# Idle-time products on TensorE, and a ring emptied by two engines, in a four-layer attention and expert kernel

**Profile.** How to read it: one execution, slowest core, us unless ns; L and a number is a source line. 1 busy time by engine, 2 the same in 40 slices (tenths; PEclk the granted TensorE clock), 3 DMA queues, 4 the chain that set the end, 5 groups by cost and what they waited for, 6 DMA issues and landing times. The chain is left out here.

```text
span 952.1 us, 16308 instructions
## 1 busy us (share of the span) xinstructions
PE 691.4 (73%) x5714; PEld 379.4 (40%) x5714; DVE 678.3 (71%) x1929; ACT 431.2 (45%) x656; POOL 364.5 (38%) x540
## 2 busy tenths in 40 slices
PE   5888999989999899989976433887327771178870
PEld 3543444334334434434414322554226660045540
DVE  5997999989999899988924678453156678865430
ACT  3715777766777577766773220222214430012220
POOL 6853222222222322222221003787643050067865
PEclk9957999999999999989989556899867796579996
DMA  4631111121112201121005551344230051014432
GB/s 111 218 114 35 35 40 42 54 78 35 47 47 71 70 29 43 43 90 36 13 13 158 179 173 42 67 89 73 26 96 1 1 155 55 0 40 73 92 53 22
DMA packets 64722, 63.29 MB, mean 66 GB/s; under 512 B 7291, under 2 KB 53381, under 8 KB 64645
## 3 DMA queue, kind: packets, MB, share of 16 engines
q1 hardware_dynamic: 53380, 53.89, 17.8%
q0 software_dynamic: 11264, 8.40, 6.6%
HBM read 35.40 MB, written 26.48 MB: 65 GB/s over the span
## 5 line engine op out<-in xcount | busy, mean ns | idle before, releaser
L882 DVE TENSOR_REDUCE blockmax<-ps 128x4 f32<-128x512 f32 x576 | 359.7, 683 | 42.5 <-PE ps L1433 20.8
L1253 ACT ACTIVATE probs<-ps 128x1024 f32<-128x1024 f32 (+3 forms) x384 | 292.1, 809 | 139.8 <-PE ps L1469 133.5
L1433 PE MATMUL ps<-ka,qa 48*128 48x256 bf16 (+3 forms) x960 | 202.1, 307 | 15.0 <-DVE blockmax L882 10.4
L574 POOL TENSOR_SCALAR_AFFINE_SELECT probs<-probs 128x512 f32<-128x512 f32 x128 | 81.0, 634 | 275.2 <-ACT probs L1253 275.2
L1485 PE MATMUL ps<-probs,vaug 128*32 128x512 f32 (+3 forms) x1536 | 168.5, 511 | 10.4 <-ACT probs L1253 6.4
L1469 PE MATMUL ps<-qa,ka 51*128 51x512 bf16 (+3 forms) x768 | 152.0, 338 | 1.7 <-ACT probs L1253 1.4
L745 POOL DMA_INDIRECT probs<-xn_dram,idx x64 | 62.2, 971 | 144.2 <-issue 85.2
L1469 PEld LDWEIGHTS ps<-qa,ka 51*128 51x128 bf16 x768 | 47.1, 94 | 135.1 <-ACT probs L1253 106.3
L1437 PE MATMUL ps<-halves_cut,halves_id 64*128 64x128 bf16 x512 | 98.9, 226 | 0.0
L1433 PEld LDWEIGHTS ps<-ka,qa 48*128 48x128 bf16 x960 | 82.3, 97 | 35.9 <-DVE blockmax L882 31.5
L1439 PE MATMUL ps<-halves_cut,halves_id 64*128 64x64 bf16 x512 | 87.8, 194 | 0.0
(11 more groups left out here) (256 smaller groups left out, 1033.6 us busy)
## 6 DMA issues: line engine op xcount, KB each, us to landing
o_dram<-osum SPq DMA_DIRECT2D x16, 256.0 KB, 2.0
xn_dram<-probs SPq DMA_DIRECT2D x16, 256.0 KB, 2.7
qa<-q_dram SPq DMA_DIRECT2D x32, 96.0 KB
ka<-k_dram SPq DMA_DIRECT2D x32, 96.0 KB
V<-wp_dram SPq DMA_DIRECT2D x8, 384.0 KB, 3.1
AO<-wp_dram SPq DMA_DIRECT2D x8, 384.0 KB, 3.2
X<-in_L_attn_a_x_dram SPq DMA_DIRECT2D x4, 512.0 KB, 7.0
qa<-q_dram SPq DMA_DIRECT2D x32, 64.0 KB
```

The costliest lines, as they stand in the source:

```text
L574: return gp.affine_select(out=out, in_=out, pattern=pattern, base=base, channel_multiplier=mult, compare_op=op, fill=fill)
L882: dve.tensor_reduce(blockmax[c][:, maxima_at(c, n):maxima_at(c, n) + 4], bank.rearrange("p (k c) -> p k c", k=4), AX.X, ALU.max).then_inc( ...
L1253: act.activation(probs[t % NP][:, 2 * pr:2 * pr + 2, off:512], ps[:, 2 * pr:2 * pr + 2, off:512], ACT.Exp, scale=SCALE).then_inc(exp_ok, 1)
L1433: ins = pe.matmul(bank[:, at * P:(at + k) * P], qa[par][mine, jp, qb * P:(qb + 1) * P], ka[par][mine, jp, kb * P:(kb + k) * P], start=True ...
```

**Starting point.**

- Median of 3 executions: 960.45 us (956.06 to 960.54)
- The profiled execution: 953.85 us, span 952.1 us
- Busy share of the span: TensorE 73%, VectorE 71%, ScalarE 45%, GpSimd 38%
- VectorE's block maxima (L882): 359.7 us, 576 of 683 ns
- Mask products of 128 columns (L1437): 98.9 us, 512 of 226 ns
- Mask products of 64 columns (L1439): 87.8 us, 512 of 194 ns
- Granted TensorE clock, whole run: 0.871

**Task.**

```python
x = x + attn_a(layernorm(x))   # causal, 16 heads of 8 channels, softmax, output product
x = x + ffn(layernorm(x))      # 8 experts, each takes its 512 best tokens (top_k), silu gate, scatter-add
x = x + attn_b(layernorm(x))   # attention between channels: scores summed over the 1024 tokens,
                               # q and k normalised per head, softmax, output product
x = x + ffn(layernorm(x))
```

**Patch.** Two of the three kinds of ring item, the transposed maxima and the outputs of the first three sequences, are emptied by ScalarE, with a semaphore of their own (`ring_moved`); GpSimd adds the outputs to X two units' work later, and VectorE only takes the statistics. Outputs stand in units 10 and 11 instead of 2 and 3, and GpSimd's division in unit 4 instead of 0. The diagonal masks of the score banks take two products of 64 columns instead of one of 128 and one of 64. TensorE makes products that nothing reads, at the places that call `keep_busy`. The channel attention has three buffers of queries and keys instead of two, and its scores come one unit later. GpSimd's `windows()` stands ahead of the groups instead of in group 0.

```diff
-Y_AT = (2, 3)
+Y_AT = (10, 11)
+LIGHT = (0, 3, 4, 11)
+def emptied_by_scalar(item):
+    return item[0] == "m" or item[0] == "y" and item[1] < B - 1
+COUNT = {}
+for item in ITEMS:
+    COUNT[item] = 1 + sum(emptied_by_scalar(i) == emptied_by_scalar(item) for i in COUNT)
...
@@ GpSimd
+            def add_y(b):
+                for c in range(2):
+                    gp.wait_ge(y_out, 2 * b + c + 1)
+                    xs = X[:, b * KB + 4 * c:b * KB + 4 * c + 4, :].rearrange("p n c -> p (n c)")
+                    gp.tensor_tensor(xs, xs, yout[c][:], ALU.add).then_inc(y_added, 1)
...
                     if t == 0:
                         split_maxima(g, 1)
-                        if g == 0:
-                            windows()
-                        if g > 1 and g % 4 == 1:
-                            normalize_o(g // 4 - 1, 0)
-                            normalize_o(g // 4 - 1, 1)
                     if t == 4 and g + 1 < NG:
                         split_maxima(g + 1, 0)
                         reached(gp, pv_ok, NU * g)
                         stage_v(g + 1)
+                        if g > 1 and g % 4 == 1:
+                            normalize_o(g // 4 - 1, 0)
+                            normalize_o(g // 4 - 1, 1)
+                    if t == 6 and g % 4 == 2 and g > 2:
+                        add_y(g // 4 - 1)
+            windows()
             of_groups(group)
@@ VectorE
-            def max_item(bank, g, c):
-                reached(dve, m_in[c], M_IN * g)
-                dve.tensor_copy(msplit[c][:], bank[0:48, 0:64].bitcast(BF16)).then_inc(ring_free, 1)
...
+                    if t == 9 and g % 4 == 2 and g > 2:
+                        b = g // 4 - 1
+                        for c in range(2):
+                            dve.wait_ge(y_added, 2 * b + c + 1)
+                            token_stats(b * KB + 4 * c, 4)
@@ ScalarE, after the two exponentials of each unit
+            def take_out(row):
+                for item in row:
+                    if not emptied_by_scalar(item):
+                        continue
+                    number = NUMBER[item]
+                    bank = ps[:, RING + number % NRING, :]
+                    act.wait_ge(ring_full, number + 1)
+                    if item[0] == "m":
+                        g, c = item[1:]
+                        reached(act, m_in[c], M_IN * g)
+                        act.activation(msplit[c][:], bank[0:48, 0:64].bitcast(BF16), ACT.Copy).then_inc(ring_moved, 1)
+                    else:
+                        b, c = item[1:]
+                        reached(act, y_added, 2 * b + c - 1)
+                        act.activation(yout[c][:], bank, ACT.Copy).then_inc(ring_moved, 1)
+                        act.wait_ge(ring_moved, COUNT[item])
+                        act.nop().then_inc(y_out, 1)
...
@@ TensorE
+            def keep_busy(bank, times):
+                for _ in range(times):
+                    pe.matmul(ps[:, bank, :], identb[:], identb[:].rearrange("p (o n) -> p o n", o=1).broadcast_to([P, 4, P]), start=True, stop=True)
...
-                        pe.matmul(bank[:, last:last + P], halves_id[low:low + 64, 0:P], halves_cut[low:low + 64, :],
+                        pe.matmul(bank[:, last:last + 64], halves_id[low:low + 64, 0:P], halves_cut[low:low + 64, 0:64],
                                   start=False, stop=False)
-                        ins = pe.matmul(bank[:, last + 64:last + P], halves_id[low:low + 64, 64:64 + P],
-                                        halves_cut[low:low + 64, 0:64], start=False, stop=True)
+                        ins = pe.matmul(bank[:, last + 64:last + P], low_id[low:low + 64, :], low_cut[low:low + 64, :],
+                                        start=False, stop=True)
...
-            def run_items(row):
+            def run_items(row, fill=0):
                 for item in row:
                     number = NUMBER[item]
                     bank = ps[:, RING + number % NRING, :]
-                    reached(pe, ring_free, number - NRING + 1)
+                    if number >= NRING:
+                        before = ITEMS[number - NRING]
+                        pe.wait_ge(ring_moved if emptied_by_scalar(before) else ring_free, COUNT[before])
+                    keep_busy(RING + number % NRING, (6 if item[1:] == (NG - 1, 1) else 2) if item[0] == "m" else fill)
+                    fill = 0
...
+            keep_busy(RING, 12)
             pe.wait_ge(qk_in[0], QK_IN)
-            run_items(FIRST_ROW)
+            for item in FIRST_ROW:
+                run_items([item], 1)
...
-                    run_items(row[0:1])
+                    run_items(row[0:1], 1 if t in LIGHT else 0)
...
             open_scores()
+            keep_busy(0, 10)
             routed(fs[0], range(6))
             run_items(LAST_ROW)
+            keep_busy(0, 18)
             routed(fs[0], range(6, 8))
...
             open_scores()
+            pe.wait_ge(fs[0].scat, fs[0].scat_0 + 64 * E)
+            keep_busy(0, 24)
             turn_first(0)
...
-                if s > 0:
-                    channel_scores(s - 1)
+                if s > 1:
+                    channel_scores(s - 2)
             through_output(0)
+            channel_scores(2 * B - 2)
             channel_scores(2 * B - 1)
...
             from_values(1)
+            keep_busy(T2B[0], 10)
             turned(0)
```

More of the change, by code:

```diff
@@ L119 @@
 LAST_ROW = [("y", B - 1, 0), ("y", B - 1, 1)]
-NUMBER = {item: n for n, item in enumerate(FIRST_ROW + [i for rows in ROWS for row in rows for i in row] + LAST_ROW)}
+ITEMS = FIRST_ROW + [i for rows in ROWS for row in rows for i in row] + LAST_ROW
+NUMBER = {item: n for n, item in enumerate(ITEMS)}
+def emptied_by_scalar(item):
[3 more added lines that the diff above has]
+    COUNT[item] = 1 + sum(emptied_by_scalar(i) == emptied_by_scalar(item) for i in COUNT)
 TOTAL = len(NUMBER)
@@ L138, in hybrid_kernel @@
     cut_low = sb("cut_low", [P, 64], BF16)
+    low_id, low_cut = sb("low_id", [P, P], BF16), sb("low_cut", [P, 64], BF16)
     ones_row = sb("ones_row", [1, 512])
@@ L181, in hybrid_kernel @@
     aoT = [sb(f"aoT{h}", [P, 512]) for h in range(2)]
+    yout = [sb(f"yout{c}", [P, 512]) for c in range(2)]
     arena = {"V": V, "AO": AO, "p0": probs[0], "p1": probs[1], "p2": probs[2], "p3": probs[3]}
@@ L275, in hybrid_kernel @@
     taken["p0"] = 0
-    qkn = [over_a("p0", [4, 2, D]) for h in range(2)]
+    taken["p1"] = 0
+    qkn = [over_a(("p0", "p0", "p1")[i], [4, 2, D]) for i in range(3)]
     ss = [sb(f"ss{h}", [P, P]) for h in range(2)]
@@ L314, in hybrid_kernel @@
     qk_in, m_in = [sem(f"qk_in{i}") for i in range(NQ)], [sem(f"m_in{c}") for c in range(2)]
-    ring_full, ring_free = sem("ring_full"), sem("ring_free")
+    ring_full, ring_free, ring_moved, y_out, y_added = (
+        sem(n) for n in ("ring_full", "ring_free", "ring_moved", "y_out", "y_added"))
     st_full, exp_ok, cut_ok, pv_ok, v_staged = (sem(n) for n in ("st_full", "exp_ok", "cut_ok", "pv_ok", "v_staged"))
@@ L435, in load_m @@
             def load_m(g, c):
-                sp.wait_ge(ring_free, NUMBER['m', g, c] + 1)
+                sp.wait_ge(ring_moved, COUNT['m', g, c])
                 for jj in range(2):
@@ L579, in _ @@
             gp.memset(halves_cut[:, 0:64], 0.0)
-            gp.memset(halves_cut[:, 64:P], NEG)
+            gp.memset(low_id[:, 0:64], 0.0)
             gp.memset(cut_low[:], 0.0)
@@ L589, in _ @@
             link(gp.memset(cut_low[0:64], 0.0))
-            gp.tensor_tensor(halves_cut[:, 0:64], halves_cut[:, 0:64], cut_low[:], ALU.add).then_inc(gp_const, 1)
+            link(gp.tensor_tensor(halves_cut[:, 0:64], halves_cut[:, 0:64], cut_low[:], ALU.add))
+            gp.tensor_copy(low_id[:, 64:P], halves_id[:, 0:64])
+            link(gp.tensor_copy(low_cut[:], halves_cut[:, 0:64]))
+            for last in (63, 127):
+                keep(low_id[:, 0:64], [[0, 64]], -last, 1, op=ALU.not_equal, fill=1.0)
+                link(keep(low_id[:, 64:P], [[0, 64]], -last, 1, op=ALU.not_equal, fill=0.0))
+                ins = keep(low_cut[:], [[0, 64]], -last, 1, op=ALU.not_equal, fill=NEG)
+                if last == 63:
+                    link(ins)
+            ins.then_inc(gp_const, 1)
             def pads(i):
@@ L894, in row_maxima, with y_item @@
                 ins.then_inc(negmax_ok, 1)
-            def max_item(bank, g, c):
-                reached(dve, m_in[c], M_IN * g)
-                dve.tensor_copy(msplit[c][:], bank[0:48, 0:64].bitcast(BF16)).then_inc(ring_free, 1)
-            def y_item(bank, b, c, number):
+            def y_item(bank, b, c):
                 xs = X[:, b * KB + 4 * c:b * KB + 4 * c + 4, :].rearrange("p n c -> p (n c)")
                 dve.tensor_tensor(xs, xs, bank, ALU.add).then_inc(ring_free, 1)
-                dve.wait_ge(ring_free, number + 1)
+                dve.wait_ge(ring_free, COUNT["y", b, c])
                 token_stats(b * KB + 4 * c, 4)
```

(24 more changed lines are left out.)

**Outcome.** Change in run time: -1.3%.

| | before | after |
|---|---|---|
| Median | 958.25 us (955.76 to 960.54, 4 executions) | 945.13 us (944.42 to 947.14, 4 executions) |
| Ratio after to before | | 0.9867, 95% interval 0.983 to 0.9904 |
| Profiled execution | 953.85 us, span 952.1 us | 944.42 us, span 942.7 us |
| Granted TensorE clock, whole run | 0.871 | 0.909 |
| TensorE busy | 691.4 us | 723.8 us |

The account below looks back on a forecast made before the run. VectorE was taken to pace the 16 attention groups, TensorE close behind. Gains of 6, 10, 2 to 4 and 2 to 4 us, with products costing 1.8 and masks returning 1.0 us a group, summed to about 21 us: 939 us, range 924 to 953.

Parts of the forecast that it names:

- The division ahead of the first mask: Output groups: division moved to unit 4 and additions to GpSimd give 3 to 4 us in each of three groups, 10 us.
- The copies off VectorE: Attention groups: ring copies go to ScalarE, 15 groups at some 0.42 us, taking 6 us off the pacing engine VectorE.
- The price of the products in the groups: Inside a group: 8 unread products at 0.23 us cost 1.8 us, 4 in light units and 4 at the two transposes.
- still under a period of 25: Attention groups: TensorE's 23 us of a group grow to about 24, which still fits within the 25 us period.
- The narrower masks: Inside a group: narrower masks take back 32 at 0.03 us, 1.0 us, against the cost of the unread products.
- The products ahead of the first banks: Before the groups, at clock 0.50: unread products bring the clock up earlier, giving 2 to 4 us.
- The last 450 us: Last 450 us: unread products with the third buffer of queries and keys may give 2 to 4 us more.
- The way to the slower side: Products delay scores, 0.8 us net in 16 groups; slow-clock ones before first banks and channel stage cost 10: 966 us; slower 0.07.

**Why the direction was right and the gain smaller than forecast.**

The change made the kernel 1.3% faster (ratio 0.9867, 0.983 to 0.9904), 13.1 us where the prediction summed to about 21. The main cause is the place of GpSimd's division and of the outputs within a group: with these two moved alone, on the kernel before, it took 945.75 against 957.06 us (ratio 0.9868), the ratio of the whole change. The third buffer of queries and keys in the channel attention, alone, gave another 6.2 us (ratio 0.9938), and most of that was given back: the narrower masks alone, added to the moved outputs, cost 4.4 us (950.16 instead of 945.75 us, and by the kernel before on the same chip a ratio of 0.9953 instead of 0.9868, with intervals that do not overlap), and the products that nobody reads gave nothing on balance (945.92 us without all of them). That the time still fell within the forecast range of 924 to 953 us is in part luck: the 6 us of copies and the 2 to 4 us at the front did not come, and the third buffer gave 6.2 us where 2 to 4 us were put down for it and the last products together.

**The division ahead of the first mask: the mechanism was right and the sum near.** It was forecast that 2.50 us of division ahead of the causal mask of unit 0, with VectorE waiting 2.99 us behind it, cost three groups 3 to 4 us each, 10 us together. Measured: 11.3 us for moving division and outputs alone. The three output groups then took 27.95 us each; in three profiled executions with the old places they took from 29.9 to 34.4 us, so the loss differs between executions. The 3 to 4 us are two things: where the clock stayed at 1.00 in the old places, an output group and the one behind it gained only 1.8 us by the move (55.45 to 53.65 us); where it had fallen to 0.85 to 0.95, as in seven of nine such groups, they gained 3.1 to 6.2 us, and with the new places it stayed at 1.00. In the changed kernel the same pair took 55.2 us, so there its other parts took back 1.6 us. The additions, which the forecast also wanted off VectorE, may stay there: with the narrower masks and no products, at full clock, the pair took 53.11 us with copies and additions on VectorE and 53.25 us with them on ScalarE and GpSimd.

**The copies off VectorE, forecast at 6 us: wrong.** VectorE was taken to pace the groups, being busy 22.9 of 25 us, and 0.42 us of copies a group to come off the end. With the narrower masks and the copies still on VectorE a group without outputs took 25.17 us at full clock; with the copies on ScalarE too, and none of the products that nobody reads, 25.18 us. VectorE's busy time in it fell from 23.33 to 23.12 us and it waited that much longer. Busy shares over 90% on two engines did not say which of them a saving would shorten.

**The price of the products in the groups: the step that failed is "still under a period of 25".** TensorE's 23 us of work were forecast to grow to 24 and to fit in beside VectorE. They grew to 24.95, and a group without outputs with them, from 25.43 to 25.66 us. With the products of the groups taken out such a group took 25.17 us at full clock, but others dropped to a clock of 0.88 and 28.2 us, and the kernel came out at 946.26 us. The products pay for drops that the narrower masks of the same change make frequent.

**The narrower masks, forecast to take back 1.0 us a group: the wrong sign.** At full clock they save 0.27 us a group. Added to the moved outputs, they made the kernel slower, 950.16 instead of 945.75 us, and the stretch from group 0 to the last 402.7 instead of 395.6 us. The trace shows where: ahead of a drop TensorE is busy 5.89 instead of 6.05 of the last 7.5 us of a group, and the granted clock over the next 7 us is 0.54 instead of 1.00, the low level of 1.2 GHz for most of it. The clock over whole executions was 0.855 to 0.863 instead of 0.871 to 0.876. In the changed kernel, with its products, the same 7.5 us hold 6.93 us of TensorE work and the clock stays at 1.00. The Trainium skill, "TensorE: Matmul & The Clock Gate", section "A second HAM failure mode: psum-queue depth-cycling", tells of a kernel in which frequent short idle times of TensorE between groups of products make the clock swing between its two levels, so that throughput is lost though its median product is as quick as that of another kernel. The drops after 5.89 of 7.5 us agree with it, but do not prove it: other groups with the same 5.89 us were followed by a clock of 1.00, and in the kernel before, with the old masks, one group without outputs fell to 0.88 (28.51 us) too.

**The products ahead of the first banks, forecast to give 2 to 4 us: wrong.** They did raise the clock, from 0.50 to 1.00, and nothing there needed it: at the low clock the 36 banks had taken 22.4 us from the first maximum to the last, which is VectorE's pace. With the products they began 4 us later and took 25.7 us, in which TensorE was busy throughout at full clock and VectorE 24.50 us: the products made TensorE the slower one. So the first exponential came 7.3 us later (in other traces with the products at least 5 us later). The low clock had cost something only behind them: with the front products taken out group 0 took 27.90 instead of 25.29 us, and the kernel 942.6 instead of 945.13 us. The rest of group 0's gain is GpSimd's 3.83 us of window copies moved out of it: with that alone group 0 fell from 29.98 to 27.41 us, though the kernel as a whole showed no gain (956.56 us, ratio 0.9999).

**The last 450 us, forecast at 2 to 4 us: the buffer was under-priced and the products over-priced.** The channel attention fell from 51.39 to 44.06 us. With the 24 products ahead of it taken out it took 44.61 us and the kernel 944.36 us; with the third buffer alone on the kernel before, 44.37 us. With two buffers TensorE stood up to 2.84 us at a unit's score products until VectorE had scaled the keys, 12.8 us in six waits; taken one unit later they were mostly ready, and 3.1 us in two waits were left. One wait of the kernel before, in TensorE's timeline:

```profile
715.05 1.24 PE L1688 MATMUL ps<-probs 128*128 128x128 f32 x8 [2.84 <-DVE probs L1126]
```

The two that are left in the changed kernel, at the end of the stage:

```profile
741.77 1.16 PE L1755 MATMUL ps<-probs 128*128 128x128 f32 x8 [0.97 <-DVE probs L1158]
...
745.04 1.16 PE L1755 MATMUL ps<-probs 128*128 128x128 f32 x8 [2.11 <-DVE probs L1158]
```

**The way to the slower side** named products that delay scores and stand at a slow clock. That was real at the front, 7.3 us at the first exponential; in the groups the products cost 0.5 us a group at full clock, where 0.8 us was named, and gave about as much back by the clock. The moved outputs and the buffer were the larger part. All products together were worth nothing: without any of them the change took 945.92 us.

What stays open: the moves of the division and of the outputs were not separated, the ring's move to ScalarE was not run by itself, and why the clock drops behind some groups and not behind others is not shown. That moved outputs and the third buffer together would give about 940 us (0.9868 times 0.9938 times 958.25) is an estimate; it was not run.

**What to carry to other kernels.**

Where a helper engine has a long job, put it behind the short ones that others wait for: moving 2.5 us of division from ahead of a mask to a unit without one, and the outputs that need it behind it, was worth 11.3 us over three groups. Where TensorE's work is shortened, read the granted clock afterwards: a saving of 0.27 us a group cost 1.1 to 2.4 us in each group whose clock dropped. Before its clock is raised with products that nobody reads, ask whether the stage waits for TensorE at all: 36 banks at clock 0.50 kept up with the engine that empties them, 22.4 us in all, and took 25.7 us at full clock with a product in each.

**What the runs showed of the hardware that was not expected.**

- Less work made TensorE slower: with the outputs moved and 64 mask columns fewer at each diagonal block some groups ran at a granted clock of 0.88 and took 27.8 us, while others of the same kernel held 0.99 to 1.00 and took 25.2 us; with the outputs moved and the wider masks all groups without outputs behind the first held 1.00 in the profiled execution. In the kernel before, with the wider masks too, one such group ran at 0.88 and took 28.51 us.
- The channel attention took 44.61 us when it started from an idle TensorE at clock 0.50, and 42.48, 44.06 and 45.96 us in three traces with 24 products ahead of it: the start cost less than the same stage differs from trace to trace, at granted clocks of 0.96, 0.92 and 0.89. With two buffers and no products it took 51.39 to 51.42 us at a clock of 0.80 in three traces and 48.55 us at 0.85 in a fourth.
